# Eight of 49 gathered columns by one-hot products: a weighted edge sum on one core

### What is the reference?

```python
h = relu(layernorm(x))                       # [6250, 64]
msg = h[src] * edge_weight[:, None]          # [200000, 64]
agg = segment_sum(msg, dst, num_segments=6250)
x = x + mlp_with_batch_norm(agg + h)
```

### What was edited?

Of each block's 49 columns, 41 are gathered as before. The other eight come from products, in two halves of four columns (`HALF = 4`, 512 edges). The table is split into three bfloat16 parts (`split`) that stand in SBUF. The source index of an edge is coded as two numbers, a lane and a half, made once from a transposed list of the indices and kept in HBM. Per half: TensorE spreads the lane codes over all partitions (`spread_codes`), VectorE compares them with seven columns of numbers (`one_hots`), TensorE multiplies the parts of the table by these one-hots and adds up in four PSUM banks (`pick`: 25 pairs of node tiles by three parts), VectorE keeps of each bank what the half's code selects (`flags`), TensorE folds this into rows (`to_rows`) and ScalarE copies them into `got` (`land`). This is done for the block after the one that is being scanned; the first block takes all its 49 columns from gathers. The sizes are `NT = 49` node tiles, `UPPERS = 7` and `PAIRED = 4`.

```diff
+BY_PE, BY_POOL, HALF = 8, T - 8, 4
+UPPERS, PAIRED = -(-NT // 8), 4
+        class ColumnsByPE:
...
+            def split(self, v, table_rows, rest, part, sig):
+                v.memset(self.parts[:, :, NT, :], 0.0)
+                step(v, v.tensor_copy(self.parts[:, 0, 0:NT, :], table_rows), sig, 1)
+                step(v, v.tensor_tensor(rest, table_rows, self.parts[:, 0, 0:NT, :], ALU.subtract), sig, 2)
+                step(v, v.tensor_copy(self.parts[:, 1, 0:NT, :], rest), sig, 3)
+                v.tensor_tensor(self.parts[:, 2, 0:NT, :], rest, self.parts[:, 1, 0:NT, :], ALU.subtract).then_inc(part.sem, 1)
+            def spread_codes(self, pe, i, b, g):
+                if g == 0:
+                    pe.wait_ge(self.codes_here[1 - b].sem, i * 32 + 32)
+                pe.wait_ge(self.hot_ready.sem, i * (4 * UPPERS) + ((2 * b + g) * UPPERS + 1))
+                for t in range(HALF):
+                    at = g * HALF + t
+                    last = nc.tensor.matmul(self.code[:, t * P:(t + 1) * P], ident[0:BY_PE, at:at + 1].to_broadcast([BY_PE, P]),
+                                            self.lane[1 - b][:, :], start=True, stop=True)
+                last.then_inc(self.spread.sem, 1)
+            def pick(self, pe, i, b, g):
+                for u in range(UPPERS):
+                    pe.wait_ge(self.hot_ready.sem, i * (4 * UPPERS) + ((2 * b + g) * UPPERS + u + 2))
+                    pairs = [w for w in range(PAIRED) if 8 * u + 2 * w < NT]
+                    for k in range(3):
+                        for w in pairs:
+                            if u == 0 and k == 0 and g == 1:
+                                pe.wait_ge(self.flagged.sem, i * 16 + (8 * b + self.turn(w) + 1))
+                            j = 8 * u + 2 * w
+                            stop = k == 2 and j + 8 >= NT
+                            last = nc.tensor.matmul(bank[w][:, :], self.parts[:, k, j:j + 2, :].rearrange("p j f -> p (j f)"), self.hot[g][:, u, :],
+                                                    start=u == 0 and k == 0, stop=stop)
+                            if stop:
+                                last.then_inc(self.picked.sem, 1)
+            def turn(self, w):
+                return (w - 1) % PAIRED
+            def to_rows(self, pe, i, b, g):
+                pe.wait_ge(self.flagged.sem, i * 16 + (8 * b + 4 * g + 4))
+                pe.wait_ge(self.landed.sem, i * 4 + (2 * b + g + 2))
+                for t in range(HALF):
+                    for w in range(PAIRED):
+                        last = nc.tensor.matmul(self.rows[:, t * D:(t + 1) * D], self.kept_half[g][:, w, t * P:(t + 1) * P], fold[:, :],
+                                                start=w == 0, stop=w == PAIRED - 1)
+                last.then_inc(self.folded.sem, 1)
+            def one_hots(self, v, i, b, g):
+                v.wait_ge(self.spread.sem, i * 4 + (2 * b + g + 1))
+                for u in range(UPPERS):
+                    v.tensor_scalar(self.hot[g][:, u, :], self.code[:, :], lanes[:, u:u + 1], None, ALU.is_equal).then_inc(self.hot_ready.sem, 1)
+            def flags(self, v, i, b, g):
+                v.wait_ge(self.folded.sem, i * 4 + (2 * b + g + 1))
+                for n in range(PAIRED):
+                    w = (n + 1) % PAIRED
+                    v.wait_ge(self.picked.sem, i * 16 + (8 * b + 4 * g + n + 1))
+                    v.scalar_tensor_tensor(self.kept_half[g][:, w, :], self.half[1 - b][:, g * HALF * P:(g + 1) * HALF * P], halves[:, w:w + 1],
+                                           bank[w][:, :], ALU.is_equal, ALU.mult).then_inc(self.flagged.sem, 1)
+            def land(self, s, i, b, g, got, done):
+                s.wait_ge(self.folded.sem, i * 4 + (2 * b + g + 3))
+                if g == 0:
+                    s.wait_ge(done.sem, i + (b + 1))
+                at = BY_POOL + g * HALF
+                s.activation(got[:, at:at + HALF, 0:D], self.rows.rearrange("p (t f) -> p t f", f=D), ACT.Copy).then_inc(self.landed.sem, 1)
...
                     @block.gpsimd
                     def _(g):
...
+                        gathers(g, index[:, 0, BY_POOL:T], got[0][:, BY_POOL:T, :], filled[0].sem, table)
...
-                                gathers(g, index[:, b, :], got[b], filled[b].sem, table)
+                                gathers(g, index[:, b, 0:BY_POOL], got[b][:, 0:BY_POOL, :], filled[b].sem, table)
+                    @block.tensor
...
+                        with pe.Fori(0, PAIRS) as i:
+                            for b in range(2):
+                                by_pe.spread_codes(pe, i, b, 0)
+                                by_pe.pick(pe, i, b, 0)
+                                by_pe.spread_codes(pe, i, b, 1)
+                                by_pe.pick(pe, i, b, 1)
+                                by_pe.to_rows(pe, i, b, 0)
+                                by_pe.to_rows(pe, i, b, 1)
+                    @block.scalar
...
+                                    by_pe.land(s, i, b, g, got[1 - b], done[1 - b])
                     @block.vector
...
                         with v.Fori(0, PAIRS) as i:
                             for b in range(2):
+                                by_pe.one_hots(v, i, b, 0)
                                 v.wait_ge(done[1 - b].sem, i + b + 1)
...
-                                v.wait_ge(filled[b].sem, 16 * T * (i + 1))
+                                v.wait_ge(filled[b].sem, i * (16 * BY_POOL) + (16 * (BY_POOL if b else T)))
+                                v.wait_ge(by_pe.landed.sem, i * 4 + (2 * b + 2))
                                 next_index(v, index[:, b, :], i, b)
                                 v.tensor_tensor(got[b][:, :, :], got[b][:, :, :], over(weight_t, D), ALU.mult).then_inc(vec.sem, 1)
+                                by_pe.one_hots(v, i, b, 1)
...
                                 for f in range(D):
+                                    if f == D // 2:
+                                        by_pe.flags(v, i, b, 0)
                                     last = v.tensor_tensor_scan(rec[b][:, :, f], cont_t, got[b][:, :, f], rec[1 - b][:, T - 1, f:f + 1], ALU.mult, ALU.add)
                                 last.then_inc(done[b].sem, 1)
+                                by_pe.flags(v, i, b, 1)
                     @block.sync
...
                                 sp.dma_start(edges(record64)[:, bass.ds((i * 2 + b) * T, T), :], rec[b][:, :, :]).then_inc(kept[b].sem, 16)
+                                sp.wait_ge(by_pe.flagged.sem, i * 16 + (8 * b + 8))
+                                by_pe.load(sp, i * (2 * T) + ((b + 3) * T + BY_POOL), b + 3)
```

More of the change, by code:

```diff
@@ L44 @@
 GROUPS = [(g, min(4, NT - g)) for g in range(0, NT, 4)]
+BY_PE, BY_POOL, HALF = 8, T - 8, 4
+UPPERS, PAIRED = -(-NT // 8), 4
+ROWS = P * 14
 class Signal:
@@ L126, in build_program @@
         chunk_dst = sb(ctx, "chunk_dst", [P, 1], I32)
+        lanes = sb(ctx, "lanes", [P, UPPERS])
+        halves = sb(ctx, "halves", [P, PAIRED])
+        fold = sb(ctx, "fold", [P, D])
         table = dram("table", [NP, D])
@@ L142, in build_program @@
         by_first = dram("by_first", [EP + NP, 1])
+        code_lane = dram("code_lane", [ROWS, P])
+        code_half = dram("code_half", [1, ROWS * P])
         def nodes(t):
@@ L563, in next_index, with __init__, load, prime @@
             v.tensor_copy(index, src_i[:, bass.ds((i * 2 + b + 2) * T, T)])
+        class ColumnsByPE:
+            def __init__(self, st, tag):
+                self.parts = sb(st, "parts", [P, 3, NT + 1, D], BF16)
+                self.hot = [sb(st, f"hot{g}", [P, UPPERS, HALF * P], BF16) for g in range(2)]
+                self.kept_half = [sb(st, f"kept_half{g}", [P, PAIRED, HALF * P]) for g in range(2)]
+                self.lane = [sb(st, f"lane{k}", [BY_PE, P]) for k in range(2)]
+                self.half = [sb(st, f"half{k}", [P, BY_PE * P]) for k in range(2)]
+                self.code, self.rows = bank[4], bank[5][:, 0:HALF * D]
+                self.codes_here = [signal(f"{tag}_codes_here{k}") for k in range(2)]
+                self.spread = signal(f"{tag}_codes_spread")
+                self.hot_ready = signal(f"{tag}_hot_ready")
+                self.picked = signal(f"{tag}_picked")
+                self.flagged = signal(f"{tag}_flagged")
+                self.folded = signal(f"{tag}_folded")
+                self.landed = signal(f"{tag}_landed")
+            def load(self, sp, first_row, n):
+                k = n % 2
+                sp.dma_start(self.lane[k][:, :], code_lane[bass.ds(first_row, BY_PE), :]).then_inc(self.codes_here[k].sem, 16)
+                sp.dma_start(self.half[k][:, :], code_half[0:1, bass.ds(first_row * P, BY_PE * P)].to_broadcast([P, BY_PE * P])).then_inc(self.codes_here[k].sem, 16)
+            def prime(self, pe, s):
+                if pe is not None:
+                    for _ in range(2):
```

(66 more changed lines are left out.)

### Where does the old version spend its time?

One profiled execution on the slowest core, in us unless ns is written; L12 is line 12 of the kernel. 1 busy time (PEld: TensorE's weight loads), 2 busy tenths in 40 slices (PEclk: granted clock), 3 DMA queues, 4 the chain that ended last, 5 costly groups with the idle time before them and its releaser, 6 DMA issues. The chain is left out here.

```text
span 19945.7 us, 154886 instructions
## 1 busy us (share of the span) xinstructions
PE 7281.3 (37%) x39425; PEld 5013.1 (25%) x39425; DVE 10415.5 (52%) x33054; ACT 2119.0 (11%) x3589; POOL 13995.7 (70%) x14897
## 2 busy tenths in 40 slices
PE   4555344444555200037988889840000100010000
PEld 2333222222222100025777777740000100010000
DVE  5777566655666422226888888852333333333333
ACT  1222222232222100000000000000000000000000
POOL 5777477766777477745777777727777677767776
PEclk6555555555555555557999999965555555555555
DMA  3333233333333211117999999932222222222222
GB/s 92 119 119 118 85 120 120 120 114 94 128 122 122 65 52 52 52 40 175 242 241 242 235 245 239 243 80 50 54 54 54 47 54 54 54 46 54 54 54 57
DMA packets 789626, 2172.83 MB, mean 109 GB/s; under 512 B 340826, under 2 KB 352700, under 8 KB 736876
## 3 DMA queue, kind: packets, MB, share of 16 engines
q1 hardware_dynamic: 179772, 955.73, 14.4%
q0 software_dynamic: 468928, 539.55, 13.0%
q10 hardware_dynamic: 140336, 670.41, 12.7%
HBM read 1298.79 MB, written 865.81 MB: 109 GB/s over the span
## 5 line engine op out<-in xcount | busy, mean ns | idle before, releaser
L568 POOL DMA_INDIRECT got<-table,index x6272 | 5982.1, 954 | 1892.6 <-issue 1890.7
L568 POOL DMA_INDIRECT got<-table_a,index x4704 | 4449.9, 946 | 1419.0 <-issue 1419.0
L563 DVE COPY index<-src_i 128x49 int32 x224 | 49.5, 221 | 7288.6 <-DMA got<-table_a,index 3991.8
L1156 PE MATMUL banks<-c_w,zt 64*128 64x256 f32 x28224 | 3351.7, 390 | 102.8 <-DVE logit L1214 55.0
L1156 PEld LDWEIGHTS banks<-c_w,zt 64*128 64x128 f32 x28224 | 2739.6, 192 | 521.9 <-DVE logit L1214 102.9
L485 PE MATMUL banks<-ident,tail_m 128*64 128x128 f32 (+1 forms) x4 | 1.6, 407 | 6258.8 <-PEq L1538 6200.5
L568 POOL DMA_INDIRECT xg<-table,index x1568 | 1482.2, 945 | 781.8 <-issue 477.6
L641 PE MATMUL banks<-ea,w 64*128 64x256 f32 (+1 forms) x1600 | 945.8, 692 | 2890.2 <-ACT hid L757 2843.0
L568 POOL DMA_INDIRECT qg<-table_q,index x1568 | 1486.9, 948 | 477.9 <-issue 469.7
L662 PE MATMUL banks<-w,hid 128*128 128x256 f32 x3136 | 1632.6, 675 | 0.0
L485 PEld LDWEIGHTS banks<-ident,tail_m 128*64 128x64 f32 (+1 forms) x4 | 0.6, 142 | 6259.7 <-issue 6259.7
(11 more groups left out here) (320 smaller groups left out, 9809.9 us busy)
## 6 DMA issues: line engine op xcount, KB each, us to landing
hc<-in_edge ACTq DMA_DIRECT2D x1576, 288.0 KB
record<-rec SPq DMA_DIRECT2D x96, 3136.0 KB, 14.4
wg<-edge_net SPq DMA_DIRECT2D x392, 512.0 KB
record<-rec SPq DMA_DIRECT2D x96, 1617.0 KB, 5.6
edge_net<-net_out ACTq DMA_DIRECT2D x64, 2048.0 KB
record<-rec SPq DMA_DIRECT2D x29, 4032.0 KB, 16.3
got<-table,index POOLq DMA_INDIRECT x6272, 2.4
got<-table_a,index POOLq DMA_INDIRECT x4704, 2.4
```

The source lines that it names most:

```text
L563: v.tensor_copy(index, src_i[:, bass.ds((i * 2 + b + 2) * T, T)])
L568: nc.gpsimd.indirect_dma_start(where[:, t, :], None, source, bass.IndirectOffsetOnAxis(ap=index[:, t:t + 1], axis=0)).then_inc(filled, 16)
L1156: last = nc.tensor.matmul(product[p % 2][:, c, :], zt[p % 2][c * D:(c + 1) * D, k, :], c_w[c * D:(c + 1) * D, k, :], start=k == 0, stop=k ...
```

### How long did it take before?

| what | value |
|---|---|
| time, median of 3 runs | 19939.39 us (19922.72 to 19942.62) |
| profiled execution: its time, its span | 19947.43 us, 19945.7 us |
| busy over the span: PE, DVE, ACT, POOL | 37%, 52%, 11%, 70% |
| gathers `got<-table,index` of four stages (L568) | 6272, 954 ns mean, 5982.1 us busy |
| of them in the weighted sum (window 6650 to 8760 us) | 1568, 1479.9 us busy, 473.2 us idle before them |
| scans of the weighted sum (L983) | 2048, 435.2 us busy |

### What was predicted before the run?

It took a serial TensorE–VectorE ring of about 57.5 us a block as the bound: 32 rings, 1840 us, plus 45 make 1885 against 1978; 93 us saved, 90 kept, so 19,850 us, 8 times in 10 between 19,740 and 20,010.

### Did it help?

The edit cost 0.6% of the run time.

The kernel takes 20060.96 us after the change (20040.03 to 20069.94, 4 runs) against 19941.0 us before it (the median of 4 runs beside them): a ratio of 1.006, with a 95% interval of 1.0043 to 1.0078. It became slower by about 120 us. The predicted time was 19,850 us.

The account below looks back on a forecast made before the run.

Parts of the forecast that it names:

- these ends: Weighted sum: first block waits for 49 gathers, then the rest of the ring, about 45 us; before, a last 18 us of VectorE.
- That the gathers paced the kernel before, and that eight fewer are worth some 310 us: Weighted sum: GpSimd gathers set 61.2 us a block; 41 gathers would make 51.2, so at most 310 us could go.
- That they would pace it no longer: After the change, 41 gathers take 51.2 us a block, less than the 57.5 us chain through TensorE and VectorE.
- That a ring of TensorE and VectorE takes their place, with these members in this order: Once per block, in series: spread, pick, spread, seven one-hots, 32 scans, four flaggings, second pick, two foldings with copy, next codes.
- The size of the ring: Serial chain of TensorE and VectorE per block: about 57.5 us, over the gathers' 51.2 and under the earlier 61.2.
- two picks: TensorE, 75 bfloat16 products of 512 columns each: 16 us at full clock, plus 1.5 us each for the clock; 35 together.
- one-hots, the first one apart: VectorE's seven compare passes at about 0.7 us each, 4.9 us, and 0.7 for the first one ahead of the first pick.
- 32 scans: VectorE, half of a block's scans, standing between the one-hots and the flaggings: 6.8 us.
- four flaggings: VectorE, after the 32 scans; the second pick waits for them because it writes the same four PSUM banks: 2.8 us.
- two foldings with the copy: TensorE, 16 products each, 0.19 us apart at low clock, with a copy between: about 4.5 us.
- spreads and hand-overs: TensorE's spreading of codes and the hand-overs between engines in each block: 3 us.
- The named way to slower, half of every pick at half clock and a ring of 66 us: TensorE's picks: half of each at half clock makes the chain about 66 us, the kernel near 20,110 us; no separate chance.

### Why was the prediction wrong?

The main cause of the slower time: the eight columns from products put a serial ring of TensorE and VectorE into every block, and this ring takes 64.15 us, 2.9 us more than the 61.2 us at which the gathers had paced the kernel. Over 31 blocks that is 90 us; the other 30 us are at the ends of the stage, where the setup, a first block that still waits for 49 gathers, and a ring that runs on behind the last scans take 116 us beside the 31 rings, against 86 us beside 31 periods before. The prediction had these ends nearly right (45 us against 18 beside 32 rounds, 27 us more). Its whole miss is the ring: 32 times the 6.65 us between the 57.5 us that it added up and the 64.15 us measured is 213 us, as much as lies between the 93 us saved that its sum gave and the 120 us lost.

**That the gathers paced the kernel before, and that eight fewer are worth some 310 us: right.** With 41 gathers a block and nothing in place of the other eight, the old kernel took 311 us less (eight out of all 32 blocks; the forecast left the first one whole). **That they would pace it no longer: right.** With 33 gathers instead of 41 the changed kernel moved by 10 us, about the first block's share of 9.9 us.

**That a ring of TensorE and VectorE takes their place, with these members in this order: right.** The trace shows each of them, and two runs shortened the ring at one place each: with the first half's flaggings ahead of the 64 scans instead of in their middle the kernel took 19831.41 us, 94 us under the kernel before; with foldings of a quarter of their size it took 19855.98 us.

**The size of the ring: wrong, and this is the step that failed.** The prediction put it at 57.5 us, between the 51.2 and the 61.2 us of the gathers. By terms, with the starts and ends of one block of 63.8 us:

| term | predicted us | measured us | from the timeline |
|---|---|---|---|
| two picks | 35 | 36.2 | 17.75 + 18.46 |
| one-hots, the first one apart | 5.6 | 5.7 | 1.04 + 4.62 |
| 32 scans | 6.8 | 6.7 | 6.74 |
| four flaggings | 2.8 | 2.6 | 2.61 |
| two foldings with the copy | 4.5 | 9.1 | 4.24 + 4.85 |
| spreads and hand-overs | 3 | 3.5 | 1.19 + 0.16 + 2.11 |
| ring | 57.5 (57.7 by the terms) | 63.8 | 7527.19 to 7590.96 |

The foldings alone are 4.6 of the 6.3 us. Averaged over the 30 blocks behind the first, they take 8.7 us and the picks 37.0, so 4.2 and 2.0 of the 6.65 us. The price of the foldings was read from a row of the kernel before, `w_l,turned 128*128 128x64 f32 x98`, 18.8 us busy, as 98 products of 0.19 us. The code that makes the row issues 49 products, one for each node tile: the row counts two records for a float32 product, so a product cost 0.38 us there, at a granted clock of 0.61 on average (6667 to 6693 us). In the changed kernel 16 products are 32 records and take 3.68 us at the full clock. The prediction does not say how 32 products of 0.19 us, 6.1 us, became 4.5 us with the copy; the full clock would account for it. An estimate with the count put right: without the 0.55 us that the second folding waited for the copy in the trace, about 4 us of the 4.5 were products, and at twice that the ring comes out at some 61.5 us. That is above the prediction's own break-even of 60.4 us ((1978 - 45) / 32), and the forecast would have been a loss of some 35 us. That the foldings stand on the ring is shown: with a quarter of their products a block took 5.9 us less.

The rest is the clock. The picks cost 36.2 us from start to start where full clock would make them 32.4 (with TensorE kept busy in the gap before it, a pick at a granted clock of 1.00 took 16.2 us to the start of the folding): in the block of the table the clock was at half for some 3.5 us of the first (a granted 0.64 on average over 4.8 us) and 4.6 us of the second (2.7 us at 0.50, then 3 us at 0.68). The gap before the second pick is 14 us, and the clock stood at half in its last 10 us; before the first pick there is no such gap, and the clock fell as that pick began, in the next block already in the second folding. So the allowance was for an idle gap, and the first pick, without one, lost as well. The prediction's 1.5 us for each pick were 1.9 in this block and 2.3 on average.

The clock's price over the whole ring can be estimated from the rows of 30 blocks: 2.1 and 2.5 us in the two picks (18.34 and 18.70 us against 16.2), 0.7 us in the second folding (4.45 against 3.72) and 0.9 us from the spread to the first pick (3.10 against 2.22), some 6 us a block, of which the prediction had put in 3. No run held the clock at full throughout; by this estimate the ring would then take some 58 us, and the clock, like the foldings, is by itself worth more than the 2.9 us that the ring is too long.

The Trainium skill's page "TensorE: Matmul & The Clock Gate" (section "Wait — 56ns, not 53.3ns?") gives the price at either level: 426.7 ns from one 512-column product to the next at 1.2 GHz, 215.7 ns at 2.4 GHz. The trace agrees: in the first block's first pick the weight loads of the products start 0.43 us apart at a granted clock of 0.50 (6800.6 to 6804.7 us), and from 6804.85 us on, at 1.00, 63 of them take 13.48 us, 0.214 each (TensorE's weight loads on the timeline).

```profile
6801.10 0.15 PEld L636 LDWEIGHTS banks<-hot,parts 128*128 128x128 bf16 x1 [0.28 <-issue]
6801.52 0.15 PEld L636 LDWEIGHTS banks<-hot,parts 128*128 128x128 bf16 x1 [0.28 <-issue]
...
6804.85 13.48 PEld L636 LDWEIGHTS banks<-hot,parts 128*128 128x128 bf16 x63 [0.19 <-issue]
```

**The named way to slower, half of every pick at half clock and a ring of 66 us: a good size for a wrong reason.** (The 66 us hold if half of a pick's time is meant; with half of its products at half clock the same terms give 70.5 us.) In the block of the table 3.5 and 4.6 us of the two picks ran at half clock, not half of them; filling the gap with products gave back 66 us in all and left the kernel slower than before.

The range of 19,740 to 20,010 us was also too narrow for a ring whose sum stood only 2.9 us under that break-even: one term of six at twice its size was enough.

### What carries over to other kernels?

A slow engine's work that is moved to idle engines comes back as a chain of hand-overs; add up that chain for one round and compare it with the round that it replaces, whatever the engines' busy shares say (after the change TensorE was busy for 75%, GpSimd for 60% and VectorE for 50% of the stretch from 7000 to 8800 us). Where the chain passes through an engine that has other work in the same block, put the link first and the other work behind it: moving four flaggings ahead of 32 scans was worth 214 us here. Before a price is taken from a row's count, check the count against the loop that makes it: a float32 product stands in these rows as two records.

### What did the runs show of the hardware that was not expected?

The granted clock fell while TensorE worked on. In the shown block the second folding begins 0.55 us after the first, TensorE is busy for 5.00 of 5.00 us, and yet the clock is 0.74 on average in it and 0.50 in the spread behind it, which took 2.07 us in place of 1.15. One block earlier the same folding and spread ran at 1.00. The four windows, the earlier block first (busy by engine, then PEclk):

```profile
7522.20:7526.00 3.80, 3.71 (x32) 3.65 (x32) 0.00 (x0) 0.04 (x1) 2.89 (x4) 1.00 0.38 132
7526.00:7527.20 1.20, 1.16 (x9) 0.96 (x8) 0.01 (x1) 0.38 (x1) 0.90 (x2) 1.00 0.14 26
```

```profile
7584.00:7589.00 5.00, 5.00 (x33) 4.88 (x33) 0.00 (x0) 0.04 (x1) 3.78 (x5) 0.74 0.30 83
7588.90:7591.00 2.10, 2.02 (x9) 1.73 (x8) 0.04 (x1) 0.38 (x1) 1.76 (x2) 0.50 0.16 31
```

This was the rule and not the exception: of the 30 blocks behind the first, the second folding took 3.7 us in 6 and 4.5 to 5.0 us in 24 (from its start to that of the spread), and in none of them did the first pick run at the full clock throughout (17.70 to 18.64 us, against 16.2). What tells the blocks apart was not tried. The other thing: products whose result nobody reads made the kernel faster. With 56 more of them in the gap, 12 us of added TensorE work a block, it took 66 us less than without.
